# Layer 2's diagonal blocks and layer 3's split factors prepared for all eight adapters during layer 0

## The diff under test

Three tables are made in DRAM for all eight adapters e: layer 2's diagonal blocks plus identity, and both factors of layer 3 already split and replicated. For each adapter SyncE loads the raw data, GpSimd adds the identity, ScalarE and VectorE split the factors after the output block of layer 0 named in `TABLE_AT`, and SyncE stores the results; the one set of buffers is used again for the next adapter, after its diagonal store has landed. In the streaming stage a tile of layer 2 comes by two DMAs (seven blocks from `w2`, one of 512 bytes per partition from the table) and needs no VectorE addition; layer 3's split factors come by two DMAs straight into `a3_split` and `b3_split`. Inside a tile of layer 2 the block on the diagonal now stands first, so the order of its sums changes. The host lays out `w2` accordingly.

```diff
 TILES = tile_order()
 PLACE = {tile: q for q, tile in enumerate(TILES)}
 L1_TILES_TO = [sum(x[0] == 1 for x in TILES[:q + 1]) for q in range(len(TILES))]
+L1_TILES_IN_SLOT = [sum(x[0] == 1 for x in TILES[q % RAW_RING:q + 1:RAW_RING]) for q in range(len(TILES))]
+L2_TILES_IN_SLOT = [q // RAW_RING + 1 - L1_TILES_IN_SLOT[q] for q in range(len(TILES))]
+
+TABLE_AT = [(0, 7), (1, 1), (1, 3), (1, 7), (2, 1), (2, 3), (2, 7), (3, 1)]
 
 AFTER_L2 = {PLACE[2, t, OT - 1] + 1: t for t in range(BATCHES - 1)}
+
+
+def landed_to(q):
+
+    return 16 * L1_TILES_IN_SLOT[q] + 32 * L2_TILES_IN_SLOT[q]
 
 
 def l1_bank(t, i):
...
 
 def cond_resid_kernel(nc, x, lang_ids, coeff, ids, mask, w0, wr, a0, b0, w1, bias1, w2, a3, b3, out):
     x1 = nc.dram_tensor("x1", [BATCHES, P, 2, KT, TOKENS], F32, kind="Internal").ap()
+
+    w2_diag = nc.dram_tensor("w2_diag", [EXPERTS, P, OT, P], F32, kind="Internal").ap()
+    a3_table = nc.dram_tensor("a3_table", [EXPERTS, ROWS3, D], F32, kind="Internal").ap()
+    b3_table = nc.dram_tensor("b3_table", [EXPERTS, P, KT * REP * 2 * RANK], F32, kind="Internal").ap()
     ctx = ExitStack()
     with ctx:
         top = [1152]
...
+        diag_sb = sb("diag_sb", [P, OT, P])
...
                 if layer == 1:
                     sp.dma_start(dst.bitcast(I32), mask[t, i]).then_inc(raw_landed[slot], 16)
                 else:
-                    sp.dma_start(dst, w2[bass.ds(expert, 1), i, :, :].rearrange("e p c -> (e p) c")
+                    sp.dma_start(raw[:, slot, 1:KT, :].rearrange(flat),
+                                 w2[bass.ds(expert, 1), i, :, P:KT * P].rearrange("e p c -> (e p) c")
+                                 ).then_inc(raw_landed[slot], 16)
+                    sp.dma_start(raw[:, slot, 0, :], w2_diag[bass.ds(expert, 1), :, i, :].rearrange("e p c -> (e p) c")
                                  ).then_inc(raw_landed[slot], 16)
 
             def id_of(t):
                 return sp.value_load(ids_row[0:1, t:t + 1], min_val=0, max_val=EXPERTS - 1)
 
+            def load_adapter(e):
+
+                if e > 0:
+                    sp.wait_ge(a3_ready, e)
+                    sp.wait_ge(b3_ready, e)
+                    sp.wait_ge(diag_stored, 16 * e)
+                sp.dma_start(diag_sb[:, :, :], w2[e, :, :, 0:P].rearrange("i p c -> p i c")).then_inc(diag_landed, 16)
+                for r in range(2 * REP):
+                    sp.dma_start(a3_raw[RANK * r:RANK * (r + 1), :], a3[e]).then_inc(a3_landed, 16)
+                sp.dma_start(b3_raw[:, :, :].rearrange("p k r -> p (k r)"), b3[e]).then_inc(b3_landed, 16)
+
+            def store_tables(e):
+                sp.wait_ge(diag_ready, e + 1)
+                sp.dma_start(w2_diag[e].rearrange("p i c -> p (i c)"), diag_sb[:, :, :].rearrange("p i c -> p (i c)")
+                             ).then_inc(diag_stored, 16)
+                sp.wait_ge(b3_ready, e + 1)
+                sp.dma_start(b3_table[e], b3_split[:, :, :, :, :].rearrange("p k r h c -> p (k r h c)").bitcast(F32)
+                             ).then_inc(table_stored, 16)
+                sp.wait_ge(a3_ready, e + 1)
+                sp.dma_start(a3_table[e], a3_split[:, :].bitcast(F32)).then_inc(table_stored, 16)
+
             def load_layer3(t, expert):
                 if t > 0:
-                    sp.wait_ge(a3_ready, t)
-                    sp.wait_ge(b3_ready, t)
-                for r in range(2 * REP):
-                    sp.dma_start(a3_raw[RANK * r:RANK * (r + 1), :],
-                                 a3[bass.ds(expert, 1), :, :].rearrange("e r o -> (e r) o")
-                                 ).then_inc(a3_landed, 16)
-                sp.dma_start(b3_raw[:, :, :].rearrange("p k r -> p (k r)"),
-                             b3[bass.ds(expert, 1), :, :].rearrange("e p c -> (e p) c")
-                             ).then_inc(b3_landed, 16)
+                    sp.wait_ge(l3_done, PAIRS * t)
+                sp.dma_start(a3_split[:, :].bitcast(F32),
+                             a3_table[bass.ds(expert, 1), :, :].rearrange("e r o -> (e r) o")).then_inc(a3_loaded, 16)
+                sp.dma_start(b3_split[:, :, :, :, :].rearrange("p k r h c -> p (k r h c)").bitcast(F32),
+                             b3_table[bass.ds(expert, 1), :, :].rearrange("e p c -> (e p) c")).then_inc(b3_loaded, 16)
 
             load_w0(0)
             for c in range(QUARTERS):
...
             load_flat(b0_raw[:, :], b0, b0_landed)
             for i in range(3, OT):
                 load_w0(i)
-
+            load_adapter(0)
+
+            made = 0
             for n in range(DUOS):
                 if n + 1 < DUOS:
                     for c in range(QUARTERS):
                         load_x(n + 1, c)
                 for i in range(OT):
                     store_x1(n, i)
+                    if made < EXPERTS and (n, i) > TABLE_AT[made]:
+                        store_tables(made)
+                        made += 1
+                        if made < EXPERTS:
+                            load_adapter(made)
                     if n == 1 and i == 0:
                         load_in1(0)
                     if n == DUOS - 1 and i >= 1:
...
             load_in1(1)
 
             sp.wait_ge(ids_landed, 16)
+            sp.wait_ge(diag_stored, 16 * EXPERTS)
+            sp.wait_ge(table_stored, 32 * EXPERTS)
             expert = id_of(0)
             for q in range(RAW_RING, len(TILES)):
                 layer, t, i = TILES[q]
...
                 diagonal = w0_raw[:, i, i, :]
                 pool.wait_ge(w0_landed[i], 16)
                 pool.tensor_tensor(diagonal, diagonal, ident[:, :], ALU.add).then_inc(w0_full, 1)
+            for e in range(EXPERTS):
+                pool.wait_ge(diag_landed, 16 * (e + 1))
+                pool.tensor_tensor(diag_sb[:, :, :], diag_sb[:, :, :],
+                                   ident[:, :].unsqueeze(1).to_broadcast([P, OT, P]), ALU.add).then_inc(diag_ready, 1)
 
         @block.tensor
         def _(pe):
...
                 return bank[b][:, (i % 2) * TOKENS:(i % 2 + 1) * TOKENS]
 
             def streamed(q, o, halves):
-                slot, i = q % RING, TILES[q][2]
+                slot, (layer, _, i) = q % RING, TILES[q]
+
+                ks = [(i + k) % KT if layer == 2 else k for k in range(KT)]
                 pe.wait_ge(hi_ready, q + 1)
                 for k in range(KT):
-                    product(o, [(hi_ring[:, slot, k, :], halves[:, 0, k, :]), (hi_ring[:, slot, k, :], halves[:, 1, k, :])],
-                            i % 2 == 0 and k == 0, False)
+                    w = hi_ring[:, slot, k, :]
+                    product(o, [(w, halves[:, 0, ks[k], :]), (w, halves[:, 1, ks[k], :])], i % 2 == 0 and k == 0, False)
                 pe.wait_ge(lo_ready, q + 1)
-                product(o, [(lo_ring[:, slot, k, :], halves[:, 0, k, :]) for k in range(KT)], False, True, tile_done)
+                product(o, [(lo_ring[:, slot, k, :], halves[:, 0, ks[k], :]) for k in range(KT)], False, True, tile_done)
 
             def layer1(q, t, i):
                 if i == 0:
...
                 streamed(q, half_of(l2_bank(t, i), i), in2[t % 2])
 
             def layer3_rank(t):
-                pe.wait_ge(b3_ready, t + 1)
+                pe.wait_ge(b3_loaded, 16 * (t + 1))
                 for k in range(KT):
                     if k % 2 == 0:
                         pe.wait_ge(in3_lo_ready, PAIRS * t + k // 2 + 1)
...
                             k == 0, k == KT - 1, rank_done if k == KT - 1 else None)
 
             def layer3_up(t):
-                pe.wait_ge(a3_ready, t + 1)
+                pe.wait_ge(a3_loaded, 16 * (t + 1))
                 pe.wait_ge(rank_ready, t + 1)
                 for i in range(OT):
                     product(half_of(l2_bank(t, i), i), [(a3_split[:, i * P:(i + 1) * P], rank_rows[:, :])],
...
                     tile = raw[:, slot, :, :].rearrange(flat)
                     if q == 0:
                         act.wait_ge(setup_step, 7)
-                    act.wait_ge(raw_landed[slot], 16 * (q // RAW_RING + 1))
+                    act.wait_ge(raw_landed[slot], landed_to(q))
                     act.activation(tile, tile.bitcast(I32), ACT.Identity, bias=coeff_pair[:, t, 1:2],
                                    scale=coeff_pair[:, t, 0:1]).then_inc(sign_ready, 1)
 
             def split_tile(q):
                 if q + 1 < len(TILES):
                     sign(q + 1)
-                act.wait_ge(full_ready, q + 1)
+                if TILES[q][0] == 1:
+                    act.wait_ge(full_ready, L1_TILES_TO[q])
+                else:
+                    act.wait_ge(raw_landed[q % RAW_RING], landed_to(q))
                 if q >= RING:
                     act.wait_ge(tile_done, q - RING + 1)
                 else:
...
                 act.activation(in3[:, 0, 2 * p:2 * p + 2, :].rearrange(flat), bank[l2_bank(t, 2 * p)],
                                ACT.Copy).then_inc(in3_hi_ready, 1)
 
```

(37 more changed lines are left out.)

## The computation

```python
x = x + L0(x, lang_ids, W, Wr, A, B)              # dense 1024x1024 + routed rank-16 experts
x = x + (x @ W1.T + b1 + (x @ (2*mask - 1)) * coeff[:, None, None])   # mask: one 1024x1024 per batch
x = x + einsum('bsi,boi->bso', x, W2[ids])        # one of 8 full 1024x1024 weights per batch
x = x + einsum('bnr,bor->bno', einsum('bni,bri->bnr', x, B3[ids]), A3[ids])   # rank 16
```

## Baseline

| what | before |
|---|---|
| median of 3 runs | 639.35 us (638.68 to 639.91) |
| the profiled execution's own time; its span | 640.43 us; 638.6 us |
| TensorE busy | 627.6 us, 98% |
| VectorE, ScalarE, GpSimd busy | 383.4, 327.4, 6.4 us |
| all idle time of TensorE put down to another engine | 6.5 us, the longest single wait 1.6 us |
| VectorE: identity onto layer 2's diagonal blocks (line 756) | 64 x 282 ns, 18.0 us |
| ScalarE: high parts of layer 3's factors (lines 576, 579) | 24 x 296 ns, 8 x 1046 ns |
| VectorE: low parts of them (lines 787, 792) | 24 x 282 ns, 8 x 1217 ns |
| GpSimd: identity onto one 128x128 block (line 318) | 707 ns |
| layer 0, duo 1: TensorE from 76.49 to 133.36 us | 280 matmuls, no idle time; output blocks 0 to 3 take 6.1 us each |
| HBM traffic over the span | 204 GB/s |

### One profiled run, no edit

The page is one execution under the profiler, slowest core; times in us unless marked ns, Lnnn a source line. Parts: engine busy times, 40 slices in busy tenths (PEclk is TensorE's granted clock), DMA queues, the critical chain, the costliest instruction groups (busy, mean ns, idle before and its releaser), DMA issues.

```text
span 638.6 us, 10886 instructions
## 1 busy us (share of the span) xinstructions
PE 627.6 (98%) x4424; PEld 589.7 (92%) x4424; DVE 383.4 (60%) x564; ACT 327.4 (51%) x430; POOL 6.4 (1%) x15
## 2 busy tenths in 40 slices
PE   7999999999999999999999999999999999999996
PEld 6978888888888889999999999999999999999996
DVE  4671422242141257797777777867957958958752
ACT  5341121112010236686686686676776766766551
POOL 1200000000000000000000000000000000000000
PEclk9999999999999999999999999999999999999999
DMA  7722291252213879996875876776776776576411
GB/s 278 317 68 98 92 337 66 67 201 96 67 66 99 262 256 336 389 337 197 320 237 198 309 235 210 286 239 208 294 242 210 296 231 214 179 220 207 128 67 67
DMA packets 49812, 131.31 MB, mean 206 GB/s; under 512 B 5730, under 2 KB 23138, under 8 KB 48738
## 3 DMA queue, kind: packets, MB, share of 16 engines
q1 hardware_dynamic: 45442, 122.75, 56.6%
q10 hardware_dynamic: 4320, 7.87, 3.3%
HBM read 105.43 MB, written 25.17 MB: 204 GB/s over the span
## 4 chain that ended last, share of the span: by engine, by line
PE 92%; DMA 4%; ACT 1%; DVE 1%; SPq 1%; issue 0%; POOL 0%; ACTq 0%
PE sums L325 92%; DMA raw<-in_mask 2%; DMA w_raw<-in_w 1%; DMA x<-x_stage 0%; DVE w_lo L664 0%; ACT w_hi L508 0%; SPq L199 0%; PE sums L415 0%; POOL w_raw L318 0%; DVE in L670 0%; ACT stage L589 0%; ACT in L516 0%; ACT hi_ring L557 0%; DVE x_stage L739 0%; SPq L248 0%
## 5 line engine op out<-in xcount | busy, mean ns | idle before, releaser
L325 PE MATMUL sums<-in,hi_ring 128*128 128x256 f32 x2048 | 266.7, 283 | 1.0 <-ACT hi_ring L557 1.0
L325 PEld LDWEIGHTS sums<-in,hi_ring 128*128 128x128 f32 x2048 | 255.0, 192 | 1.3 <-ACT hi_ring L557 1.2
L765 DVE TENSOR_TENSOR lo_ring<-raw,hi_ring 128x1024 fp32r<-128x1024 f32 x128 | 156.0, 1219 | 24.8 <-ACT hi_ring L557 24.3
L557 ACT ACTIVATE hi_ring<-raw 128x1024 fp32r<-128x1024 f32 x128 | 134.8, 1053 | 30.9 <-PE sums L325 19.9
L325 PE MATMUL sums<-in,lo_ring 128*128 128x256 f32 x1024 | 143.7, 283 | 0.0
L325 PE MATMUL sums<-in,w_hi 128*128 128x512 f32 x512 | 136.2, 398 | 1.7 <-ACT in L516 0.9
L325 PEld LDWEIGHTS sums<-in,lo_ring 128*128 128x128 f32 x1024 | 132.1, 192 | 0.0
L325 PEld LDWEIGHTS sums<-in,w_hi 128*128 128x128 f32 x512 | 93.2, 188 | 19.9 <-issue 1.4
L739 DVE TENSOR_TENSOR x_stage<-sums,x_stage 128x512 fp32r<-128x512 f32 x32 | 22.1, 690 | 130.4 <-ACT x_stage L536 130.4
L536 ACT ACTIVATE x_stage<-sums 128x512 fp32r<-128x512 f32 x32 | 19.1, 598 | 154.8 <-PE sums L325 151.9
L753 DVE TENSOR_TENSOR raw<-raw,w_full 128x1024 f32<-128x1024 f32 x64 | 78.1, 1220 | 27.0 <-ACT raw L546 26.7
(11 more groups left out here) (75 smaller groups left out, 254.3 us busy)
## 6 DMA issues: line engine op xcount, KB each, us to landing
raw<-in_mask SPq DMA_DIRECT2D x64, 512.0 KB, 4.5
raw<-in_w SPq DMA_DIRECT2D x64, 512.0 KB, 4.1
x<-x_stage SPq DMA_DIRECT2D x64, 256.0 KB, 2.7
in<-x SPq DMA_DIRECT2D x8, 2048.0 KB, 9.1
raw_x<-in_x SPq DMA_DIRECT2D x16, 512.0 KB, 6.7
out<-stage ACTq DMA_DIRECT2D x30, 256.0 KB, 3.9
w_raw<-in_w SPq DMA_DIRECT2D x8, 512.0 KB, 11.9
w_full<-in_w SPq DMA_DIRECT2D x8, 512.0 KB, 4.7
```

What stands on the lines that cost most here:

```text
L325: mm = pe.matmul(o, w, v, start=first and n == 0, stop=last and n == len(parts) - 1, skip_group_check=True)
L557: act.activation(hi_ring[:, q % RING, :, :], raw[:, q % RAW_RING, :, :], ACT.Copy).then_inc(hi_ready, 1)
L765: dve.tensor_tensor(lo_ring[:, q % RING, :, :].rearrange(flat), raw[:, q % RAW_RING, :, :].rearrange(flat), hi_ring[:, q % RING, :, :].bit ...
```

## A guess before measuring

The prediction took TensorE to bound the kernel, so removed VectorE and ScalarE work gains nothing; 639.35 us plus 1 us of stall in each of layer 0's duos 1 and 2 gave 641.3 us, between 638.8 and 646.5.

## Timing with the edit

New time over old: 1.0243, so slower.

The kernel with the change takes 654.49 us (median of 4 runs, 654.22 to 656.63) against 639.32 us before in the same session: 2.4% slower, ratio 1.0243 with a 95% interval of 1.0231 to 1.0255. The profiled execution has a span of 652.7 us against 638.6 us.

The account below looks back on a forecast made before the run.

Parts of the forecast that it names:

- The work taken from VectorE and ScalarE brings nothing: Streaming of layers 1 and 2: 18 us of additions and about 30 us of splits were hidden behind TensorE, so no gain.
- The place and the mechanism of the loss: Layer 0, duos 1 and 2: last input quarter, split behind adapter factors, done near 115.7 but needed near 115.3.
- The size of the waits: Layer 0, duos 1 and 2: TensorE stall counted as 1 us each, 0 to 3 us by the landing times.
- the sum: Layer 0, duo 1: timeline of stores, loads and splits, with landings near 95.5 and 111.5, giving a 0.5 us stall.
- the predicted stall of 0.5 us: Layer 0, duo 1: TensorE's wait for the last input quarter, half way through block 5; duo 2 repeats it.
- The additional pieces of 512 bytes and the later loads of the last batch stay within the slack of the weight ring: Streaming stage: additional 512-byte pieces and the later start of the last batch's loads should fit the ring's slack.
- The strongest way to the other side: Layer 0 and early streaming: landings 1 us earlier, both stalls vanish, relieved VectorE removes the 1 us wait: 638.3 us.
- the one wait of the early streaming stage: Near 260 us: TensorE's 1 us wait for layer 1's last tile of batch 0; nothing removed stands ahead of it.

## Looking back

### Why the prediction was wrong

Forecast was 641.3 us, in a range of 638.8 to 646.5, with a loss from stalls in duos 1 and 2 of layer 0. The measured 654.5 us lies outside. The main cause of the measured outcome: ScalarE and VectorE stand in order behind the loads of an adapter's factors, so the last quarter of the next duo's input comes late and TensorE waits 4.2 us in duo 1 and 3.6 us in duo 2; and after each wait it runs some microseconds at half its clock, which costs 5.8 us more. The waiting alone, 7.8 us on 639.3, would already have gone beyond the range. With only the order of the two splits exchanged, so that the input quarter comes before the factors, the kernel took 641.98 us instead of 654.49.

- **The work taken from VectorE and ScalarE brings nothing: right.** In the stretch from 400 to 500 us VectorE's busy time fell from 77.5 to 70.4 us and ScalarE's from 71.5 to 67.9, and TensorE did 836 matmuls where it had done 837.
- **The place and the mechanism of the loss: right.** The prediction named duo 1 and duo 2 of layer 0, the split of the last input quarter standing behind the split of an adapter's factors, and the middle of output block 5 as the moment at which that quarter is needed (near 115.3; the last matmul that TensorE could do ended at 115.4).
- **The size of the waits: wrong, by the landing times.** The prediction let adapter 1's factors land near 95.5 and adapter 2's near 111.5, and counted 1 us of stall for each duo, 0 to 3 as the bounds. They landed at 98.2 and 115.4. For the store of 512 KB of diagonal blocks the sum took 3.5 us, though the rows of the kernel before have 4.1 us for a load of that size; it took 4.55. The last of adapter 1's factors landed 5.0 us after SyncE had issued it, where the sum left 2.8. Of the 3.9 us by which adapter 2's factors came late, 1.4 came from the first landing, since layer 0's store of block 2, and with it the next round, waited for VectorE to catch up (103.0 instead of 101.6). The other 2.5 arose in the second round: store, issuing and landing took 4.5, 4.2 and 3.6 us instead of 3.7, 3.7 and 2.5. The 3.9 us make of the predicted stall of 0.5 us about the measured 4.2. The order in which SyncE puts these transfers out is what made them late: with the factors' loads issued ahead of the diagonal's, without waiting for its store, the same landings came 4.3 and 4.6 us earlier, at 93.9 and 110.8, adapter 1's last one 1.5 us after its issue, and the kernel took 644.20 us.
- **The step that was missing: what TensorE's clock does after a wait.** The sum had no term for it. Before 119.6 us TensorE had been idle for 4.2 us; from 120 to 124 the granted clock was 0.50, that is 1.2 GHz, and it did 14 matmuls in 4 us, and was back at 2.4 GHz (1.00) from 128 on. Duo 2 shows the same: 3.6 us idle, then 15 matmuls at 0.50 from 184 to 188. The duos' growth less the waiting is 2.6 us in duo 1 and 3.2 us in duo 2. With 18 needless matmuls put into each wait the clock stayed at 1.00 and the kernel took 648.73 us, 5.8 us less than without them, while the quarter was as late as ever. The Trainium skill's page "TensorE: Matmul & The Clock Gate", section "HAM oscillation — how this bites in real kernels", describes a matmul kernel in which each wait for data is followed by work at the throttled clock. This trace agrees, with 0.50 granted behind both waits.
- **The additional pieces of 512 bytes and the later loads of the last batch stay within the slack of the weight ring: wrong in one place, by little.** For the last batch SyncE stood 24.7 us until layer 3 of the batch before was done, then had the layer 3 tables and three weight tiles to load at once; TensorE waited 0.92 us near 634 us. With those tables loaded after the tiles, on top of the input quarter split first, that wait was gone and the kernel took 640.22 us; with the input quarter first alone it took 641.98.
- **The strongest way to the other side, both stalls gone and the one wait of the early streaming stage too: did not come.** It needed landings 1 us earlier than counted; they came 2.7 and 3.9 us later. The 1 us wait in the early streaming stage shrank to about half (TensorE was busy 39.46 of 40 us instead of 39.00), with layer 0 ending 13 us later, and that was worth nothing beside the rest.

What stays open: with the input quarter split first and the last tables loaded last the kernel is still 0.1% above before (1.0003 to 1.0022), which no row of the traces accounts for. And why the landings took so long was not taken apart: the 512-byte pieces of the diagonal's load, the table stores still under way, and in duo 1 a load of 2 MB issued right behind the factors were all moving at once.

### What to carry to other kernels

Work moved off busy but hidden engines saves nothing, and what it is replaced by must be costed as a wait: before putting a split or copy into an in-order engine's program, list what stands behind it and when its first consumer needs that, and put the work that the bound engine needs ahead of whatever waits for a DMA. Cost a landing by what else is in the queue at that moment, and what was issued ahead of it, not by the median of other transfers. And a wait of TensorE of some 4 us is to be priced with the time at half clock behind it: here 7.8 us of waiting cost 13.6. A wait of 1.57 us, in the kernel with the factors' loads issued first, left the clock at 1.00.

### What the runs showed of the hardware that was not expected

While GpSimd adds the identity to an adapter's diagonal blocks, about 2.4 us, VectorE can be held until it is done. In the kernel with the input quarter split ahead of the factors, VectorE's product of two 128x4 tiles, 162 ns in the median, took 2.31 us. VectorE, then GpSimd, of that kernel (start us, us):

```profile
129.44 0.17 DVE L774 TENSOR_SCALAR stat<-stat 128x4 f32<-128x4 f32 x1
129.64 2.31 DVE L775 TENSOR_TENSOR stat<-stat 128x4 f32<-128x4 f32 x1
131.99 0.19 DVE L776 TENSOR_TENSOR pick<-pick,stat 128x32 f32<-128x32 f32 x1
```

```profile
129.54 2.39 POOL L366 TENSOR_TENSOR diag_sb<-diag_sb,ident 128x1024 f32<-128x1024 f32 x1 [15.02 <-DMA diag_sb<-in_w]
```

The tiny operation began 0.1 us after GpSimd's and ended only when that one did, at 131.93. It stands in the chain of small steps that compute layer 0's gates, for which TensorE waits, and in that trace duo 1 took 57.20 us instead of 56.87. With the factors' loads issued ahead of the diagonal's, the addition met the low part of the input quarter instead: 3.29 us instead of 1.23, done 1.1 us after GpSimd's, and TensorE waited 1.57 us for it. The kernel with the change has the same: an operation of 0.19 us on a 128x32 tile took 2.42 us from 130.80, beside an addition that ended at 133.17. Such an addition is work that the change itself brought in. The Trainium skill's page "SBUF — State Buffer", section "SBUF: two separate sides", says that "the shared pair is an **exclusive lock**, not a bandwidth split" between GpSimd and VectorE operations with two inputs in SBUF. These rows agree: 2.31 us against 0.16, and an end together with GpSimd's, not a slowdown in proportion.
